# Queries rotated by one column, keys 128 columns wide, squares on ScalarE

## The diff under test

Four things change. The queries of an image lie rotated by one: columns 1 to 227, then a zero column that stands for query 0. The second scores product then takes queries from column T - 1 on, 115 columns with that last one, so the table's last column gives query 0 its second half and line 504's products are gone; Y's copy puts the last column first again in a second, short copy. The keys are taken 128 columns wide (the 14 extra rows of the result are not read). The squares of queries and keys are made by ScalarE into `xs`, the rows' buffer, two tiles deep, and VectorE only sums them. The copies from the turned blocks go into rows of 458 columns.

```diff
--- before.py
+++ after.py
@@ -85,7 +85,8 @@
     HALF = PS // 2
     KT = 2 * C
     assert HALF * PS == 128
-    QW = S + T
+    QW = S + T + 1
+    PW = 2 * S + 2
     XW = D + NE
     LN_EPS, RMS_EPS = 1e-5, 1e-6
     LT = NTILES // GROUPS
@@ -157,16 +158,16 @@
         xs = s1("xs", [T, NT, D])
         xsT = s1("xsT", [128, KC, W])
         qkraw = s1("qkraw", [T, NT, 2 * D])
-        sqb = s1("sqb", [T, 2 * D])
         ss = s1("ss", [T, NT, 2 * H])
         rn = s1("rn", [T, NT, 2 * H])
+        sqb = xs[:, :, :].rearrange("p (k t) d -> p k (t d)", k=2)
         qkp = s1("qkp", [T, NT, 2 * H, HP], F16)
-        qkT = s1("qkT", [128, 2, H // 2, 2, S], F16)
+        qkT = s1("qkT", [128, 2, H // 2, PW], F16)
         v1 = s1("v1", [T, NT, H, HV])
         pr = [s1(f"pr_{k}", [T, 2, QW]) for k in range(4)]
         zrow = pr[0][0:H, :, :].rearrange("p h q -> p (h q)")[:, 0:2 * S - 1]
         mrow = pr[1][0:H, :, :].rearrange("p h q -> p (h q)")[:, 0:S]
-        yU = s1("yU", [128, 4, S])
+        yU = s1("yU", [128, 4, S + 1])
         nwt = s1("nwt", [T, NT * 2 * H])
         ident_h = s1("ident_h", [T, T], F16)
         yrec = s1("yrec", [T, 2, H])
@@ -176,7 +177,7 @@
         h0_copy = s1("h0_copy", [T, NT, D])
         stage = s1("stage", [128, 2, NT, D])
         hy, xn2 = stage[0:T, 0, :, :], stage[0:T, 1, :, :]
-        junk = qkT[0:T, 0, :, :, :].rearrange("p c s w -> p (c s w)").bitcast(BF16)[:, 0:NT * D].rearrange("p (t d) -> p t d", d=D)
+        junk = qkraw[:, 0, :].bitcast(BF16).rearrange("p (t d) -> p t d", d=D)
         hT = s1("hT", [128, 2, MC, W], F16)
         hT_words = hT[:, :, :, :].rearrange("p a m w -> p (a m w)").bitcast(F32)
         st = s1("st", [T, NT, 6])
@@ -187,7 +188,7 @@
         r2 = s1("r2", [T, NT])
         rstd2 = s1("rstd2", [T, NT])
         mtmp = hT_words[0:T, :]
-        wqkv_raw = qkT[:, :, :, :, :].rearrange("p b c s w -> p (b c s w)").bitcast(F32)[:, 0:KC * 3 * D].rearrange(
+        wqkv_raw = qkT[:, :, :, :].rearrange("p b c w -> p (b c w)").bitcast(F32)[:, 0:KC * 3 * D].rearrange(
             "p (c n) -> p c n", n=3 * D)
         w1m_raw = hT_words[:, 0:KC * HID].rearrange("p (c n) -> p c n", n=HID)
         w2m_raw = stage[:, :, :, :].rearrange("p a t d -> p (a t) d")
@@ -275,6 +276,7 @@
         evacuated = [sem(f"evacuated{k}") for k in range(2)]
         ln1_stats, ln1_scales, xs_done = sem("ln1_stats"), sem("ln1_scales"), sem("xs_done")
         qk_scaled, qk_high, qk_copied, qk_normed = sem("qk_scaled"), sem("qk_high"), sem("qk_copied"), sem("qk_normed")
+        qk_squared, qk_summed = sem("qk_squared"), sem("qk_summed")
         scores_done, exp_done, probs_done, pv_done, y_normed = (
             sem("scores_done"), sem("exp_done"), sem("probs_done"), sem("pv_done"), sem("y_normed"))
         y_zeroed, y_copied, y_turned = sem("y_zeroed"), sem("y_copied"), sem("y_turned")
@@ -478,9 +480,10 @@
                 lo = HP * hh
                 rows = slice(lo, lo + HP)
                 dst = SC[g % 2]
-                keys, queries = qkT[rows, b, pair, 0, :], qkT[rows, b, pair, 1, :]
-                pe.matmul(dst[0:T, hh, 0:S], keys[:, 0:T], queries, start=True, stop=True)
-                last = pe.matmul(dst[0:T, hh, S:QW], keys[:, T:S], queries[:, T:S], start=True, stop=True)
+                columns = qkT[rows, b, pair, :]
+                queries = columns[:, S + 1:2 * S + 1]
+                pe.matmul(dst[:, hh, 0:S], columns[:, 0:128], queries, start=True, stop=True)
+                last = pe.matmul(dst[:, hh, S:QW], columns[:, T:T + 128], queries[:, T - 1:S], start=True, stop=True)
             last.then_inc(scores_done, 1)
 
         QUADS = H // 4
@@ -499,9 +502,7 @@
             for h, p, y in heads:
                 pe.matmul(y, v1[:, 2 * b, h, :], p[:, 0:S], start=True, stop=False, skip_group_check=True)
             for h, p, y in heads:
-                pe.matmul(y[:, T:S], v1[:, 2 * b + 1, h, :], p[:, S:QW], start=False, stop=False, skip_group_check=True)
-            for h, p, y in heads:
-                last = pe.matmul(y[:, 0:1], v1[:, 2 * b + 1, h, :], v1[:, 2 * b + 1, h, HD:HV], start=False, stop=True,
+                last = pe.matmul(y[:, T - 1:S], v1[:, 2 * b + 1, h, :], p[:, S:QW], start=False, stop=True,
                                  skip_group_check=True)
             last.then_inc(pv_done, 1)
 
@@ -777,8 +778,8 @@
             sp.wait_ge(rows_out, 32)
             for k in range(2):
                 h = k * (H // 2)
-                sp.dma_start(bias_t[:, h:h + H // 2, 0:S],
-                             bass.AP(zrow_d, h * T * pitch + T - 1, [[pitch, T], [T * pitch, H // 2], [1, S]])).then_inc(toeplitz_in, 16)
+                sp.dma_start(bias_t[:, h:h + H // 2, 0:S - 1],
+                             bass.AP(zrow_d, h * T * pitch + T, [[pitch, T], [T * pitch, H // 2], [1, S - 1]])).then_inc(toeplitz_in, 16)
             sp.dma_start(mtmp, mrow_d[:, :].rearrange("h s -> (h s)").partition_broadcast(T)).then_inc(toeplitz_in, 16)
             for dst, src in ((wo[:, :, :], Wo), (wr[:, :, :], Wr), (w2m_raw, W2), (w1m_raw, W1)):
                 if src is W1:
@@ -1028,7 +1029,10 @@
 
         def qkT_block(k):
             lo = 2 * (k % 4)
-            return qkT[:, k // 4, lo:lo + 2, :, :].rearrange("p c s w -> p (c s w)")
+            return qkT[:, k // 4, lo:lo + 2, 0:2 * S]
+
+        def turned_block(part, k):
+            return part.g("qkT", k)[:, 0:W].bitcast(F16).rearrange("p (c w) -> p c w", c=2)
 
         def act_evacuate(part, key, dst, cols=W):
             part.wait_filled(act, *key)
@@ -1046,7 +1050,7 @@
 
             def qkT_evacuate(part, k):
                 part.wait_filled(act, "qkT", k)
-                act.copy(qkT_block(k), part.g("qkT", k)[:, 0:W].bitcast(F16)).then_inc(evacuated[part.bank("qkT", k)], 1)
+                act.copy(qkT_block(k), turned_block(part, k)).then_inc(evacuated[part.bank("qkT", k)], 1)
 
             def silu(part, key):
                 part.wait_filled(act, *key)
@@ -1065,6 +1069,10 @@
                     part.wait_filled(act, "qk", t)
                     act.activation(qkraw[:, t, :], part.g("qk", t)[0:T, 0:2 * D], ACT.Identity,
                                    scale=word(w_unscale, QKV_K, T)).then_inc(evacuated[part.bank("qk", t)], 1)
+                    part.wait_evacuated(act, "qk", t)
+                    if part.kind != "first" or t >= 2:
+                        act.wait_ge(qk_summed, NT * j + (t - 1))
+                    act.activation(sqb[:, t % 2, :], qkraw[:, t, :], ACT.Square).then_inc(qk_squared, 1)
 
             def values(part):
                 for b in range(2):
@@ -1108,8 +1116,9 @@
                     part.wait_filled(act, "yq", 1)
                 elif part.kind != "first":
                     act.wait_ge(y_turned, 2 * j)
-                act.copy(yU[:, 2 * bank:2 * bank + 2, :].rearrange("p q s -> p (q s)"),
-                         Y[bank][:, 0:2 * S]).then_inc(y_copied, 1)
+                src = Y[bank][:, 0:2 * S].rearrange("p (q s) -> p q s", q=2)
+                act.copy(yU[:, 2 * bank:2 * bank + 2, 1:S + 1], src)
+                act.copy(yU[:, 2 * bank:2 * bank + 2, 0:1], src[:, :, S - 1:S]).then_inc(y_copied, 1)
 
             def squares(part):
                 for b in range(2):
@@ -1368,9 +1377,11 @@
 
                 dve.wait_ge(toeplitz_in, 16 * 3)
                 m = mtmp.rearrange("p (h q) -> p h q", q=S)
-                dve.tensor_tensor(bias_t[:, :, S:QW], bias_t[:, :, 0:T], m[:, :, T:S], ALU.subtract).then_inc(table_diff, 1)
+                dve.memset(bias_t[:, :, S - 1:S + 1], 0.0)
+                dve.memset(bias_t[:, :, QW - 1:QW], 0.0)
+                dve.tensor_tensor(bias_t[:, :, S + 1:S + T], bias_t[:, :, 0:T - 1], m[:, :, T + 1:S], ALU.subtract).then_inc(table_diff, 1)
                 dve.wait_ge(table_diff, 1)
-                dve.tensor_tensor(bias_t[:, :, 0:S], bias_t[:, :, 0:S], m, ALU.subtract).then_inc(table_diff, 1)
+                dve.tensor_tensor(bias_t[:, :, 0:S - 1], bias_t[:, :, 0:S - 1], m[:, :, 1:S], ALU.subtract).then_inc(table_diff, 1)
 
             def scaled_weights():
                 dve.wait_ge(weights_in, 16 * 4)
@@ -1378,7 +1389,9 @@
                     last = dve.tensor_scalar(w1m_raw[:, c, :], w1m_raw[:, c, :], lnw[:, 1, c:c + 1], None, ALU.mult)
                 last.then_inc(mlp_folded, 1)
                 dve.wait_ge(table_exp, 1)
-                step(dve.memset(bias_t[:, :, 0:1], 1.0))
+                dve.memset(bias_t[:, :, S - 1:S], 1.0)
+                dve.memset(bias_t[:, :, S:S + 1], 0.0)
+                step(dve.memset(bias_t[:, :, QW - 1:QW], 1.0))
 
             def evacuate(part, key, dst, cols=W):
                 part.wait_filled(dve, *key)
@@ -1443,12 +1456,12 @@
                     dve.scalar_tensor_tensor(hT[:, 1, m, :], hid_bank(m), 0.0, hT[:, 0, m, :],
                                              ALU.max, ALU.subtract).then_inc(hid_low_done, 1)
 
```

(34 more changed lines are left out.)

## The program it belongs to

```python
q = _normalize_kq(q)   # kq * rsqrt(sum(kq^2) + KQ_EPS), per head
k = _normalize_kq(k)
attn = jnp.einsum('bqhd,bkhd->bhqk', q, k) + bias
attn = attn * scale[None, :, None, None]
causal = pos[None, :] - pos[:, None] < 0          # key index < query index
attn = jnp.where(causal[None, None], attn, -1000000.0)
attn = jax.nn.softmax(attn, axis=-1)
y = jnp.einsum('bhqk,bkhd->bqhd', attn, v)
```

## Where the time went without the edit

| | before |
|---|---|
| median of 3 runs | 3949.5 us (3944.61 to 3953.42) |
| profiled execution, its time | 3950.07 us |
| its span | 3948.3 us |
| granted TensorE clock, mean | 0.966 |
| PE (TensorE matmul) busy | 3561.6 us, 90% |
| PEld (weight load) busy | 2313.4 us, 59% |
| DVE (VectorE) busy | 2668.9 us, 68% |
| ACT (ScalarE) busy | 2120.2 us, 54% |
| POOL (GpSimd) busy | 1748.8 us, 44% |

### Profiler output for the unedited kernel

One profiled execution on the slowest core, in us unless ns is written; L12 is line 12 of the kernel. 1 busy time (PEld: TensorE's weight loads), 2 busy tenths in 40 slices (PEclk: granted clock), 3 DMA queues, 4 the chain that ended last, 5 costly groups with the idle time before them and its releaser, 6 DMA issues. The chain is left out here.

```text
span 3948.3 us, 83655 instructions
## 1 busy us (share of the span) xinstructions
PE 3561.6 (90%) x28672; PEld 2313.4 (59%) x28672; DVE 2668.9 (68%) x5563; ACT 2120.2 (54%) x3488; POOL 1748.8 (44%) x1395
## 2 busy tenths in 40 slices
PE   2799999999999999999999981599999999999997
PEld 1466766666666666666667661355555555555554
DVE  3777877778777787877878767755455545555554
ACT  1555555555555555555555543256565656565664
POOL 1233243332433334333343320266666766676766
PEclk9899999999999999999999985699999999999999
DMA  7422323223232322323223108133333233323323
GB/s 131 61 41 49 52 48 54 43 51 50 45 54 45 53 46 45 54 48 52 43 45 54 32 12 225 37 45 65 46 67 66 46 66 47 64 45 66 47 45 46
DMA packets 297487, 219.80 MB, mean 56 GB/s; under 512 B 107846, under 2 KB 284680, under 8 KB 297208
## 3 DMA queue, kind: packets, MB, share of 16 engines
q1 hardware_dynamic: 188562, 155.40, 20.7%
q0 software_dynamic: 107264, 62.29, 10.4%
q10 hardware_dynamic: 1496, 0.01, 0.0%
HBM read 115.76 MB, written 62.74 MB: 45 GB/s over the span
## 5 line engine op out<-in xcount | busy, mean ns | idle before, releaser
L1756 DVE SCALAR_TENSOR_TENSOR hTs<-hTe,scales,hTs 128x456 f16<-128x456 f32 x514 | 322.4, 687 | 444.0 <-ACT hTs L1231 444.0
L1932 POOL DMA_INDIRECT out_dram<-contrib,idx_cur x256 | 522.2, 2040 | 103.8 <-issue 78.5
L1536 DVE TENSOR_TENSOR pr<-pr,bias_t 114x684 f32<-114x684 f32 x512 | 481.6, 966 | 85.3 <-ACT pr L1090 85.3
L958 PE MATMUL SC<-xgT,ws 128*128 128x456 f16 x2316 | 468.4, 357 | 0.0
L1925 POOL DMA_INDIRECT xg<-xn_rows,idx_cur x264 | 401.0, 1519 | 117.6 <-issue 61.5
L1090 ACT ACTIVATE pr<-SC 114x684 f32<-114x684 f32 x512 | 374.6, 746 | 145.1 <-PE SC L483 145.1
L402 PE MATMUL G<-img,w1t 128*128 128x392 f32 x768 | 344.9, 540 | 73.6 <-DMA img<-turned 57.0
L1876 POOL CAST qkp<-qkraw 114x256 f16<-114x256 f32 x128 | 91.1, 737 | 722.2 <-DVE qkraw L1467 722.2
L958 PEld LDWEIGHTS SC<-xgT,ws 128*128 128x128 f16 x2316 | 227.1, 98 | 220.3 <-issue 2.1
L544 PE MATMUL SC<-yT,w1m 128*128 128x456 f16 x1536 | 321.8, 356 | 18.8 <-DVE yT L1437 18.2
L1231 ACT ACTIVATE hTs<-hTe,scales 128x456 f16<-128x456 f32 x514 | 330.8, 670 | 0.0
(11 more groups left out here) (280 smaller groups left out, 7213.3 us busy)
## 6 DMA issues: line engine op xcount, KB each, us to landing
raw<-in_x_dram SPq DMA_DIRECT2D x192, 196.0 KB, 6.3
img<-turned SPq DMA_DIRECT2D x384, 98.0 KB, 2.8
we<-in_L_ffn_W_dram SPq DMA_DIRECT2D x34, 1024.0 KB, 7.4
out_dram<-stage SPq DMA_DIRECT2D x32, 456.0 KB
xn_rows<-stage SPq DMA_DIRECT2D x32, 456.0 KB
xg<-xn_rows,idx_cur POOLq DMA_INDIRECT x264, 3.8
out_dram<-contrib,idx_cur POOLq DMA_INDIRECT x256, 5.4
bias_by_distance<-pr SPq DMA_DIRECT2D x1, 2429.6 KB, 29.7
```

The lines of the kernel that those rows point to most:

```text
L958: last = pe.matmul(RING[bank2(key)][:, 0:W], ws1[eb][:, wp, c, m * 128:(m + 1) * 128], xgT[:, xp, c, :], start=c == 0 and i == 0, stop=c = ...
L1536: dve.tensor_tensor(pr[g % 4][:, :, :], pr[g % 4][:, :, :], bias_t[:, 2 * pair:2 * pair + 2, :], ALU.mult).then_inc(probs_done, 1)
L1756: dve.scalar_tensor_tensor(hTs[:, 1, m, :], hTe[:, m, :], scale_at(scales, 2, e), hTs[:, 0, m, :], ALU.mult, ALU.subtract).then_inc(h_spli ...
L1932: pool.indirect_dma_start(out=out_rows, out_offset=bass.IndirectOffsetOnAxis(ap=idx_cur[k4][:, t:t + 1], axis=0), in_=contrib[k][:, t, :], ...
```

## Timing with the edit

About level: a run takes 0.49% less time than it did.

| | before | after |
|---|---|---|
| median | 3949.44 us (6 runs, 3944.61 to 3953.42) | 3929.22 us (6 runs, 3926.2 to 3933.68) |
| span of the profiled execution | 3948.3 us | 3926.6 us |
| PE busy | 3561.6 us | 3536.5 us |
| DVE busy | 2668.9 us | 2580.3 us |
| ACT busy | 2120.2 us | 2194.4 us |

The ratio is 0.9951 (95% interval 0.9938 to 0.9964): 20 us faster. The forecast was 51 us faster, 3898 us, and its range ended at 3930.

A forecast was written before the change was run, and what follows sets the result against it. TensorE was taken to set the attention stage's pace most of the time, with short waits for ScalarE and VectorE. 1.2 + 0.2 + 0.5 - 0.3 = 1.6 us a pass, 51 us in 32 passes: 3898 us, range 3865 to 3930.

The forecast's parts named there:

- largest term: Probabilities-times-values blocks: dropping line 504's one-column products saves 1.9 us of TensorE issue a pass, counted as 1.2 after waits.
- squares' term: Mask work on VectorE starts about 1.4 us earlier without four squares, shortening TensorE's 0.85 us wait: 0.5 us a pass.
- costs: Short second ScalarE copies after four Y copies, perhaps 0.2 us a pass, and products one column longer, below 0.1.
- The step that failed: Third products, first weight load to next scores' first load: 0.24 us of TensorE issue, 8 blocks, 1.9 us a pass.
- The discount on top: Middle of the attention stage: ScalarE's exponentials and copies hold TensorE, so 1.9 us a pass saved counts as 1.2.
- The wider key loads: Score blocks: 128-column key loads take 99 ns beside 124, but lie beneath the streams already; 0.2 us a pass.
- The way to a slower kernel: Odd query start and 458-column rows slow scores and qkT copies by over 1.6 us a pass: about 3965 us; slower 0.06.

## Looking back

### Why the prediction was wrong

**The main cause.** The forecast's largest term, 1.2 of 1.6 us a pass, was the removal of the one-column products that gave query 0 its second half. Removed alone, they gave 0.16 us a pass (70.13 to 69.97 us; the kernel took 3943.92 us beside 3947.79 us, ratio 0.9991, interval 0.9981 to 1.0001). The whole change gained 0.50 us a pass, 16 of its 20 us; of the 1.1 us a pass that were missing this term accounts for 1.04. (The squares' term missed by 0.32 more, and costs counted 0.24 too high made up for most of that.)

**The step that failed** took the time from a set's first weight load to the next work's first load, 0.24 us, as what the set costs. That is not its cost: most of it passes between the last products of a block and the next work even without the set. From the end of the second products' loads to the next work's first load it was 0.22 us with the set; without it, 0.19 us of idle time stood there, and the block went from 0.74 us to 0.71. Doubled, the products made the block 0.79 us, and fourfold 0.95 us: 0.03, 0.05 and then 0.08 us for each set, and 0.16 for the second set in one block of the eight, never 0.24. Blocks of this kind agree: over some 60 ahead of scores in each trace the means are 0.707 us without the set, 0.737 with one, 0.791 with two and 0.954 with four. An explanation in between, that the streams of the products before hide the first set and the next would cost its whole issue, was tried by the same runs and missed too (it wanted up to 0.2 us for each further set in every block; with two sets a pass grew by 0.40 us, where it wanted 0.9 to 1.6). Which part of the machine the 0.19 us belong to, these traces don't show.

**The discount on top was aimed wrong.** The forecast let ScalarE's waits eat 0.7 of 1.9 us. The saving had been counted too large by a factor of eight before any wait could take a share; of at most 8 x 0.03 = 0.24 us, 0.16 reached the pass.

**The wider key loads came out in size, by luck: the reason given for it failed.** 0.2 us a pass was forecast and 0.22 measured with that part alone (ratio 0.9981, interval 0.9968 to 0.9994). The forecast took a scores block's 0.28 us for what its 684 columns need at 2.4 GHz (684 / 2.4 = 285 ns), so that the loads would lie beneath the streams, and put a guess of 0.2 on the rest. But with the wider loads the block took 0.26 us, less than its 686 columns would need one after another (286 ns). The kernel before shows why:

```profile
1050.31 0.13 PEld L482 LDWEIGHTS SC<-qkT 64*114 64x114 f16 x2
1050.31 0.31 PE L482 MATMUL SC<-qkT 64*114 64x228 f16 x2
...
1050.60 0.30 PEld L402 LDWEIGHTS G<-img,w1t 128*128 128x128 f32 x2
```

Two heads, each in its own 64 rows, are multiplied at the same time: two products of 300 ns take 0.31 us together, so they start within 0.01 us of each other. The columns, then, did not fill the block. The loads fell from 124 to 93 ns, and the block by the same 0.03 us, from 0.29 to 0.26; 16 blocks a pass make 0.5 us of it, and less than half reached the pass. The Trainium skill ("TensorE: Matmul & The Clock Gate", section on weight-path perf modes) says that the fast weight load is on when the number of weights is 128 and the type is not FP32. The trace agrees, in the loads of 64 rows too: 124 ns with 114 columns, 93 with 128.

**The squares on ScalarE had the right sign, and their size was off:** 0.5 us a pass forecast, 0.18 measured alone (0.9989, interval 0.9979 to 1.0). VectorE's mask work was to start 1.4 us earlier. VectorE came to it some 1.6 us earlier, but then waited 0.63 us for the first exponential, so the work started 0.95 us earlier (1035.01 - 1027.79 = 7.22 us behind ScalarE's table load, instead of 1043.65 - 1035.48 = 8.17). The gain was to come from TensorE's wait of 0.85 us for VectorE's work on the MLP output. With the squares moved alone that wait summed to 23.7 us over 28 passes, exactly as before. The lead had shrunk on the way there: to 0.44 us at the third mask product, for which VectorE waited 0.42 us for an exponential, and to 0.31 us at the copy of a turned block, which waits for TensorE's own transposes (0.39 us before, 0.68 us with the change). It was still 0.31 us at the work on the MLP output, and TensorE came to its wait earlier by about as much. The kernel before, then the changed one:

```profile
1043.65 1.65 DVE L1536 TENSOR_TENSOR pr<-pr,bias_t 114x684 f32<-114x684 f32 x2
...
1046.42 1.06 DVE L1536 TENSOR_TENSOR pr<-pr,bias_t 114x684 f32<-114x684 f32 x1
...
1047.88 0.63 DVE L1481 COPY qkT<-G 128x912 f16<-128x912 f16 x1 [0.39 <-PE G L467]
...
1050.82 0.87 DVE L1507 SCALAR_TENSOR_TENSOR stage<-G,r,stage 114x256 f32<-114x256 f32 x2
```

```profile
1035.01 1.66 DVE L1549 TENSOR_TENSOR pr<-pr,bias_t 114x686 f32<-114x686 f32 x2 [0.63 <-ACT pr L1098]
...
1038.29 0.91 DVE L1549 TENSOR_TENSOR pr<-pr,bias_t 114x686 f32<-114x686 f32 x1 [0.42 <-ACT pr L1098]
...
1039.88 0.63 DVE L1494 COPY qkT<-G 128x912 f16<-128x912 f16 x1 [0.68 <-PE G L469]
...
1042.82 0.87 DVE L1520 SCALAR_TENSOR_TENSOR stage<-G,r,stage 114x256 f32<-114x256 f32 x2
```

What the 0.18 us came from is another wait, which the forecast did not name: 0.24 us ahead of the first probabilities-times-values block. Waits of this kind fell from 57 (23.0 us) to 29 (16.2 us).

**The costs were counted too high:** 0.3 us a pass for the short Y copies and longer products. With the copies left out of the changed kernel, a pass was 0.06 us shorter, and 0.16 + 0.22 + 0.18 - 0.06 is the 0.50 us that the change gained, which leaves nothing for the longer products.

**The way to a slower kernel did not open.** The forecast feared the rotated queries' odd start and the copies into rows of 458 columns. The rotated queries' odd start left a product at 268 ns (267 from an even column, both with the wider keys), and the copies into the longer rows took 925 ns (922 before).

### What to carry to other kernels

To price an instruction that is to be removed, compare the whole block with and without it, or find a like block that lacks it; the distance from its start to the start of the next work also holds what the instructions ahead of it would leave behind. Ask the same of a wait: an engine that starts earlier gains nothing at a later wait if it must first wait again for the engine that is waiting. Before a block is called bound by its columns, look whether its products run at the same time. Three small parts tried one by one, and the length of a steady pass read from each trace, closed this sum to 0.01 us a pass, where the times of whole runs could hardly tell them from nothing.

### What the runs showed of the hardware

- Small products in four column groups are very cheap: a set that the trace records as eight weight loads and eight products of one column added 0.03 to 0.08 us to a block, and 0.16 us at most, in one block of the eight.
- Two products in different halves of the rows ran at the same time: two of 228 columns, 300 ns each, took 0.31 us together. Key loads that were 31 ns shorter still made the block of four such products 0.03 us shorter.
- More TensorE instructions in a loop can cost far more than their work. With three more sets in each block (34816 weight loads in the whole kernel instead of 28672) TensorE stood still for 5.0 us in each pass, with 197 instruction packets in 1700 us instead of 3, two of them in each stop, and the granted clock fell within the stop and averaged 0.56 in the 4 us behind it: 248 us in all, while one more set cost 13 us and had 1 such packet in the same window. That the stop is a wait for these fetches is inferred from the two coming together. The Trainium skill ("Advanced Engine Details and Errata", section "ISA Cache") gives TensorE's instruction cache as 128 KB in lines of 16 KB. The trace agrees as to the size of a fetch, 3.23 MB / 197 = 16.4 KB; where exactly the limit lies for this loop was not tried.
